# Repair by quarters: four flagged groups of 32 rows from four lists in one pass

**Profiler page.** One profiled execution on the slowest core, in us unless ns is written; L12 is line 12 of the kernel. 1 busy time (PEld: TensorE's weight loads), 2 busy tenths in 40 slices (PEclk: granted clock), 3 DMA queues, 4 the chain that ended last, 5 costly groups with the idle time before them and its releaser, 6 DMA issues. The chain is left out here.

```text
span 3076.1 us, 68491 instructions
## 1 busy us (share of the span) xinstructions
PE 2563.7 (83%) x18828; PEld 1639.5 (53%) x18829; DVE 2582.5 (84%) x18309; ACT 1848.6 (60%) x2384; POOL 1749.2 (57%) x3806
## 2 busy tenths in 40 slices
PE   7846988888888888888888888834563999999998
PEld 4522444444444444444444444422453999999998
DVE  5748999999999999999999999948563777777774
ACT  2215998989989899898998899821120222222222
POOL 1006888888888888888888888800062121121112
PEclk9877999999999999999999999965666999999999
DMA  6972121211212112121121211012243222222221
GB/s 189 260 191 68 39 68 31 68 40 31 68 39 68 31 43 65 31 69 39 37 62 40 68 31 48 22 33 57 66 134 110 67 68 55 71 57 64 60 46 17
DMA packets 135625, 204.02 MB, mean 66 GB/s; under 512 B 26704, under 2 KB 101712, under 8 KB 132176
## 3 DMA queue, kind: packets, MB, share of 16 engines
q1 hardware_dynamic: 109008, 169.15, 20.2%
q0 software_dynamic: 17920, 29.52, 4.6%
q10 hardware_dynamic: 8320, 1.05, 0.2%
HBM read 132.23 MB, written 69.50 MB: 66 GB/s over the span
## 5 line engine op out<-in xcount | busy, mean ns | idle before, releaser
L600 DVE MAX8 a_cand<-a_sc 128x8 f32<-128x43 f32 (+1 forms) x12288 | 1573.3, 197 | 50.4 <-ACT a_sc L539 50.2
L539 ACT COPY a_sc<-a_ps_s 128x1024 f32<-128x1024 f32 x512 | 520.9, 1017 | 158.2 <-PE a_ps_s L441 155.5
L550 ACT ACTIVATE a_pT<-a_ps_e 128x1024 f32<-128x1024 f32 x512 | 522.1, 1020 | 88.3 <-PE a_ps_e L462 85.1
L458 PE MATMUL a_ps_e<-a_floor,a_onesb 128*128 128x384 bf16 x1024 | 336.8, 329 | 199.8 <-ACT a_pT L550 197.3
L1477 POOL DMA_INDIRECT out<-e_y,e_xin x80 | 123.9, 1549 | 609.1 <-ACT e_y L1602 579.0
L532 ACT ACTIVATE a_side<-a_sc,a_next_under 128x1024 bf16<-128x1024 f32 x384 | 445.8, 1161 | 2.6 <-POOL a_next_under L719 2.4
L460 PE MATMUL a_ps_e<-a_big,a_side 128*128 128x128 bf16 x4096 | 394.4, 218 | 0.0
L462 PE MATMUL a_ps_e<-a_qs,a_ks 99*128 99x512 bf16 x1024 | 390.8, 382 | 0.0
L460 PEld LDWEIGHTS a_ps_e<-a_big,a_side 128*128 128x128 bf16 x4096 | 313.3, 97 | 145.2 <-issue 0.6
L494 PE MATMUL a_ps_o<-a_pT,a_vs 128*32 128x512 f32 x2048 | 368.7, 601 | 1.1 <-ACT a_pT L550 1.1
L1534 PE MATMUL e_ps_gu<-e_xh,e_wl 128*128 128x256 f32 x1280 | 361.8, 283 | 5.0 <-DVE e_xl L1613 5.0
(11 more groups left out here) (213 smaller groups left out, 5277.2 us busy)
## 6 DMA issues: line engine op xcount, KB each, us to landing
scr_v<-p_vp SPq DMA_DIRECT2D x32, 512.0 KB, 6.0
a_vs<-scr_v SPq DMA_DIRECT2D x32, 512.0 KB, 5.7
a_mask<-in_mask SPq DMA_DIRECT2D x32, 512.0 KB, 6.8
scr_k<-p_kp SPq DMA_DIRECT2D x96, 128.0 KB, 2.4
a_ks<-scr_k SPq DMA_DIRECT2D x32, 384.0 KB, 4.6
a_qs<-scr_q SPq DMA_DIRECT2D x192, 64.0 KB, 5.1
scr_disp<-a_blank SPq DMA_DIRECT2D x16, 650.0 KB, 8.1
e_xin<-scr_disp SPq DMA_DIRECT2D x40, 260.0 KB, 2.7
```

Source lines behind the costliest of these rows:

```text
L458: nc.tensor.matmul(ps_e[:, i * S + OWN * P:(i + 1) * S], onesb[:], floor[:], start=True, stop=False)
L539: nc.scalar.copy(sc[:, T % SCORES, :], ps_s[:]).then_inc(copied, 1)
L550: nc.scalar.activation(pT[:, 2 * n:2 * n + 2, :].rearrange("p k q -> p (k q)"), ps_e[:], ACT.Exp).then_inc(expd, 1)
L600: ins = nc.vector.max(c[:, 8 + n:8 + n + 7 * CH + 1:CH], sc[:, T % SCORES, pl.cut[n]:pl.cut[n + 1]])
```

**Starting point.**

| what | us |
|---|---|
| median of three runs | 3082.75 |
| lowest and highest run | 3081.56, 3084.01 |
| span of the profiled execution, first to last instruction | 3076.1 |
| repair in it: first instruction (2022.18) to first instruction of routing (2177.97) | 155.8 |
| busy over the span: TensorE, VectorE, ScalarE, GpSimd | 2563.7, 2582.5, 1848.6, 1749.2 |

**Computes.**

```python
# sixteen heads; q, k, v from the normalised x and from the context
scores = jnp.einsum('bhqd,bhkd->bhqk', q, k) / jnp.sqrt(DK)
scores = jnp.where(mask[:, None] == 0, NEG, scores)
vals, idx = jax.lax.top_k(scores, 32)          # the 32 best of 1024 keys, per row
p = jax.nn.softmax(vals, axis=-1)
ctx = the 32 chosen rows of v, weighted by p
x = x + tanh(g_xattn) * (ctx @ Wo.T + bo)
x = x + tanh(g_ffn) * moe(layernorm(x))        # eight experts, two for each token
```

**Patch.** The flags are now made for quarters of tiles, 32 rows each. Attention counts into 64 rows of PSUM instead of 16 (one for each quarter of each of 16 tiles). Repair makes four lists, one for each quarter, on partitions 0, 32, 64 and 96; the number of passes is the number of flags in the longest list. A pass takes one entry of each list: each engine that loads or writes reads four tile numbers, and the four quarters stand side by side on the 128 partitions. Where a list is shorter, its entry is tile 0. q is loaded once for each quarter and spread to its six terms by a matmul and a copy; the product with v gives rows on the partitions, so that the output needs no transposition.

```diff
+        self.QUADS = 4
+        self.QR = P // self.QUADS
...
# attend
-                    mm = nc.tensor.matmul(ps_c[0:TILES, :], row_of[:, i, :], side[:, T % SIDES, h * 512:(h + 1) * 512],
+                    mm = nc.tensor.matmul(ps_c[0:QUADS * TILES, :], row_of[:, i * QUADS * TILES:(i + 1) * QUADS * TILES], side[:, T % SIDES, h * 512:(h + 1) * 512],
...
-                nc.scalar.activation(counts[:], ps_c[0:TILES, :], ACT.Copy, accum_out=lows[:, I:I + 1]).then_inc(summed, 1)
+                nc.scalar.activation(counts[:], ps_c[0:QUADS * TILES, :], ACT.Copy, accum_out=lows[:, I:I + 1]).then_inc(summed, 1)
...
# repair: a tile number, read by an engine
-            tile = eng.value_load(flagged_tiles[0:1, bass.ds(i, 1)], min_val=0, max_val=NT - 1)
-            return tile // TILES, tile % QT, tile % TILES // QT
+            return eng.value_load(flagged_tiles[QR * c:QR * c + 1, bass.ds(i + 1, 1)], min_val=0, max_val=NT - 1)
...
# SyncE
-            sp.dma_start(flat[:], lows[:]).then_inc(in_flat, 16)
-            def tile(I, t, j):
-                take(sp, free)
-                for term, part, n in pl.q_spans:
-                    sp.dma_start(q[term * DK:(term + n) * DK, :], ...
-                for term, part, n in pl.k_spans:
-                    sp.dma_start(k[term * DK:(term + n) * DK, :], ...
-                sp.dma_start(mask[:], ...
+            sp.wait_ge(flat_zeroed, 1)
+            for c in range(QUADS):
+                sp.dma_start(flat[QR * c:QR * c + 1], lows[c * TILES:(c + 1) * TILES, :]).then_inc(in_flat, 16)
+            def load(i):
+                take(sp, free)
+                for c in range(QUADS):
+                    tile = tile_at(sp, i, c)
+                    I, t, j = tile // TILES, tile % QT, tile % TILES // QT
+                    sp.dma_start(qu[:, c, :], ...
+                    for term, part, n in pl.k_spans:
+                        sp.dma_start(k[term * DK:(term + n) * DK, c, :], ...
+                    sp.dma_start(mask[rows_of[c]], ...
...
# TensorE
+            pe.wait_ge(number_ready, 1)
+            nc.tensor.matmul(ps_o[0:1, 0:P], number[:], ident[:], start=True, stop=True).then_inc(number_turned, 1)
...
-                    mm = nc.tensor.matmul(ps_s[:, h * 512:(h + 1) * 512], q[:], k[:, h * 512:(h + 1) * 512],
-                                          start=True, stop=True)
+                nc.tensor.matmul(ps_q[0:KR, 0:P], spread[:], qu[:].rearrange("r c n -> r (c n)"), start=True, stop=True
+                                 ).then_inc(q_spread, 1)
+                take(pe, q_sb)
+                    for c in range(QUADS):
+                        mm = nc.tensor.matmul(ps_s[rows_of[c], h * 512:(h + 1) * 512], q[:, rows_of[c]],
+                                              k[:, c, h * 512:(h + 1) * 512], start=True, stop=True, tile_position=(0, QR * c))
...
-                    mm = nc.tensor.matmul(ps_o[0:VW, :], v[:, c, :], exT[:, c * P:(c + 1) * P],
+                    mm = nc.tensor.matmul(ps_o[:, 0:QUADS * VW], exT[:, c * P:(c + 1) * P], v[:, :, c, :],
...
-                take(pe, out_sb)
-                nc.tensor.transpose(ps_u[:, 0:VW], outT[:], ident[0:VW, 0:VW]).then_inc(out_turned, 1)
...
# ScalarE: the load of v
-                act.dma_start(v[:], ...
+                for c in range(QUADS):
+                    tile = tile_at(act, i, c)
+                    act.dma_start(v[:, c], ...
...
# VectorE: the number of passes, and the write
-            link(V.tensor_reduce(number[:], bad[:], AX_X, ALU.add))
-            link(V.tensor_copy(total[:], number[:]))
+            V.tensor_reduce(number[:], bad[:], AX_X, ALU.add).then_inc(number_ready, 1)
+            dve.wait_ge(number_turned, 1)
+            link(V.max(most[:], ps_o[0:1, 0:P]))
+            link(V.tensor_copy(total[:], most[0:1, 0:1]))
...
-                V.tensor_copy(outT[:], ps_o[0:VW, :]).then_inc(out_sb, 1)
-                link(V.reciprocal(rden[:], ps_u[:, DK:DK + 1]))
-                link(V.tensor_scalar(attn[:, (I // G) * QT + t, bass.ds((I % G) * (HG * DK) + j * DK, DK)], ps_u[:, 0:DK], rden[:], None, ALU.mult))
+                link(V.reciprocal(rden[:], ps_o[:, DK:DK + 1]))
+                for c in range(QUADS):
+                    tile = tile_at(dve, i, c)
+                    rows = rows_of[c]
+                    ins = V.tensor_scalar(attn[rows, (tile // (G * TILES)) * QT + tile % QT,
+                                               bass.ds((tile // QT % (G * HG)) * DK, DK)],
+                                          ps_o[rows, VW * c:VW * c + DK], rden[rows, :], None, ALU.mult)
+                link(ins)
```

More of the change, by code:

```diff
@@ L313, in attend @@
     SIDES = 12
+    QUADS = pl.QUADS
     END = NT + 15
@@ L345, in attend @@
         rden = sb("a_rden", [P, 2, QT])
-        row_of = sb("a_row_of", [P, TILES, TILES], BF16)
+        row_of = sb("a_row_of", [P, TILES * QUADS * TILES], BF16)
         mask = sb("a_mask", [P, 2, S2], I32)
         sign = sb("a_sign", [P, S2], BF16)
-        counts = sb("a_counts", [TILES, 512])
+        counts = sb("a_counts", [QUADS * TILES, 512])
         attn, lows, nonzero, odd = keep["attn"], keep["lows"], keep["nonzero"], keep["odd"]
@@ L430, in _ @@
         def _(pe):
-            pe.wait_ge(consts, 10 + TILES)
+            pe.wait_ge(consts, 10 + QUADS)
             def scores(T):
@@ L697, in _ @@
             nc.gpsimd.tensor_copy(identb[:], ident[:]).then_inc(consts, 1)
-            for i in range(TILES):
-                nc.gpsimd.memset(row_of[:, i, i:i + 1], 1.0).then_inc(consts, 1)
+            for c in range(QUADS):
+                pool.wait_ge(consts, 10 + c)
+                ends = (c * TILES, c * TILES + (TILES - 1) * (QUADS * TILES + 1) + 1)
+                nc.gpsimd.memset(row_of[pl.QR * c:pl.QR * (c + 1), ends[0]:ends[1]:QUADS * TILES + 1], 1.0).then_inc(consts, 1)
             def to_sides(T):
@@ L790, in repair @@
     G, TILES, KB, HG, DK, VW, KR, S2, QT = pl.G, pl.TILES, pl.KB, pl.HG, pl.DK, pl.VW, pl.KR, pl.S2, pl.QT
+    QUADS, QR = pl.QUADS, pl.QR
     NT = pl.ITER * TILES
+    KU = 3 * DK
     attn, lows, nonzero, odd = keep["attn"], keep["lows"], keep["nonzero"], keep["odd"]
@@ L796, in repair @@
         sem = lambda name: ctx.enter_context(nc.semaphore(name))
-        ones = sb("g_ones", [P, 1])
+        blocks = sb("g_blocks", [P, P])
         ident = sb("g_ident", [P, P])
[L800 to L805, removed]
-        total = sb("g_total", [1, 1], I32)
[L807 to L810, removed]
+        spread = sb("g_spread", [KU, KR], BF16)
+        countup = sb("g_countup", [P, NT])
+        flat = sb("g_flat", [P, TILES, pl.ITER])
+        bad = sb("g_bad", [P, NT])
+        mask_bad = sb("g_mask_bad", [P, pl.TT])
+        number = sb("g_number", [P, 1])
+        eight = sb("g_eight", [P, 8])
+        most = sb("g_most", [1, 8])
+        total = sb("g_total", [1, 1], I32)
+        flagged_tiles = sb("g_flagged", [P, NT + 1], I32)
+        qu = sb("g_qu", [KU, QUADS, QR], BF16)
+        q = sb("g_q", [KR, QUADS * QR], BF16)
+        k = sb("g_k", [KR, QUADS, S2], BF16)
+        v = sb("g_v", [P, QUADS, KB, VW])
         mask = sb("g_mask", [P, S2], I32)
@@ L817, in repair @@
         exT = sb("g_exT", [P, S2])
-        outT = sb("g_outT", [VW, P])
         rden = sb("g_rden", [P, 1])
@@ L821, in repair @@
         ps_t = [psum(f"g_ps_t{i}") for i in range(2)]
-        ps_o = psum("g_ps_o", P)
-        ps_u = psum("g_ps_u", VW)
+        ps_o = psum("g_ps_o")
+        ps_q = psum("g_ps_q")
+        zeroed = sem("g_zeroed")
+        flat_zeroed = sem("g_flat_zeroed")
         made = sem("g_made")
@@ L829, in repair @@
         sums_ready = sem("g_sums_ready")
+        number_ready = sem("g_number_ready")
+        number_turned = sem("g_number_turned")
         flags_ready = sem("g_flags_ready")
@@ L834, in repair @@
         in_flat = sem("g_in_flat")
-        in_pe = sem("g_in_pe")
-        in_dve = sem("g_in_dve")
+        in_q = sem("g_in_q")
+        in_k = sem("g_in_k")
+        in_mask = sem("g_in_mask")
+        q_spread = sem("g_q_spread")
+        q_sb = sem("g_q_sb")
         scored = sem("g_scored")
@@ L843, in repair @@
         out_ready = sem("g_out_ready")
-        out_sb = sem("g_out_sb")
-        out_turned = sem("g_out_turned")
         block = ctx.enter_context(nc.Block())
+        rows_of = [slice(QR * c, QR * (c + 1)) for c in range(QUADS)]
         def number_of(eng):
@@ L850, in number_of, with tile_at @@
             return eng.value_load(total[0:1, 0:1], min_val=0, max_val=NT)
-        def tile_at(eng, i):
-            tile = eng.value_load(flagged_tiles[0:1, bass.ds(i, 1)], min_val=0, max_val=NT - 1)
-            return tile // TILES, tile % QT, tile % TILES // QT
+        def tile_at(eng, i, c):
+            return eng.value_load(flagged_tiles[QR * c:QR * c + 1, bass.ds(i + 1, 1)], min_val=0, max_val=NT - 1)
         def flagged(eng, body):
@@ L861, in flagged @@
                 with eng.Fori(0, n) as i:
```

(157 more changed lines are left out.)

**After the run.** Change in run time: +334.3%.

The changed kernel takes 13392.47 us (median of four runs, 13352.15 to 13424.42) against 3082.15 us for the kernel before (the median of four runs too; 3082.75 us above is that of the first three). The ratio is 4.3433, 95% interval 4.3343 to 4.3522. The kernel is slower by 10310 us.

The account below looks back on a forecast made before the run. Repair runs alone on the path to the end, limited by VectorE, about 145 us. Three passes: 24 + 2 x 19 + 27 + 5 = 94 us, so 51 us less: 3032 us, range 3010 to 3062 us.

Parts of the forecast that it names:

- The number of passes: Repair's loop: after the change it would equal the longest of the four lists, three or four entries instead of eight tiles.
- The guess of one bad row for each flagged tile: Repair's lists: eight flags in 512 tiles look like one bad row each, spread by chance over four quarters.
- the likeliest case of the prediction: Repair's longest list has three entries, in about half of the cases, giving 3032 us.
- The price of a pass and of the stage: Repair: a pass at 19 us instead of 15.6; the stage 94 us with three passes, against 145 before.
- The first load: Repair, from the list of tiles to the first selection: 24 us, against 11.9 us before.
- the tail: Repair, from the last selection to the last write: 27 us, against 24.3 us before.
- preparation: Repair, ahead of the passes: making four lists costs 5 us more.
- the saving of repair: Repair as a whole: 51 us less with three passes, 32 us less with four.
- the four writes on VectorE: Repair's pass: four result writes cost about 4 us; today's one takes 0.23 us behind 0.81 us of idling.
- the loads on SyncE: Repair's pass: 20 descriptors issued instead of 10, at 0.35 to 0.6 us each, with register work between them.
- That term: Attention's count matmuls: they keep their 512 columns, so no change in time was expected there.
- The way to the other side: Repair: several quarters of each tile flagged, eight passes remain, 189 us, time 3127 us; slower by over 0.2% had chance 0.07.

**Why the prediction was wrong.**

**The number of passes.** The prediction took 3032 us, in a range of 3010 to 3062, from the sentence that the number of passes is the longest of the four lists, as the description of the change has it too. That step failed. The code takes the maximum over 128 partitions, of which four hold a list. On the other 124 the flag array holds its filler, 0, which is compared with the right count and found unlike it for every tile. So the kernel makes 512 passes of 19.90 us instead of eight of 15.6 us, and 64 steps of list making of 2.35 us instead of one. Of the 10310 us by which it is slower, the passes are 10061 us and the list some 150 us. The cause is shown twice: with the filler alone set to the right counts, the changed kernel makes 3 passes and takes 3068.8 us; with the filler then left at 0 for 128 of the 512 tiles, it makes 128 passes and takes 5600.6 us. Both were to be read in the full diff, a fill with 0 on 128 partitions ahead of four loads of one partition each, and the maximum over `0:P`. The prediction followed the four rows that are loaded, not the 124 that are not.

**The guess of one bad row for each flagged tile.** The prediction took eight flagged tiles for eight bad rows, spread by chance over the quarters. With the filler right the longest list has three entries, the likeliest case of the prediction. That fits the guess and does not show it: no run counts the flags in the four lists.

**The price of a pass and of the stage.** The prediction put a pass at 19 us; measured are 19.90 in the long loop and 19.3 as the mean of the two steps of the three-pass kernel. The first load was put at 24 us and took 19.2; the tail was put at 27 us and takes 33.5; preparation was put 5 us above that of before and is 3.6 us above (13.5 against 9.9 us, up to the last write of the list). The tail is longer because two rounds of four writes stand in it, 6.25 and 6.24 us with the reciprocal ahead of them, where the kernel before has two single writes of 1.2 us each. The errors cancel, which is luck: the saving of repair was put at 51 us for three passes, and with the right filler it is 50.5 us (105.3 us against 155.8 us).

**What makes a pass dearer.** It was put down to the four writes on VectorE and to the loads on SyncE. Here is one pass of the changed kernel, from its timeline:

```profile
5007.72 1.34 DVE L1064 COPY_PREDICATED g_s<-g_mask,g_ps_s 128x1024 f32<-128x1024 int32 x1 [0.24 <-PE g_ps_s L958]
...
5018.45 0.17 DVE L1084 RECIPROCAL g_rden<-g_ps_o 128x1 f32<-128x1 f32 x1 [0.19 <-remote]
...
5019.68 5.83 ACTq L992 DMA_DIRECT2D g_v<-scr_v  x4
5020.19 0.22 DVE L1088 TENSOR_SCALAR attn<-g_ps_o,g_rden 32x16 f32 x1 [1.56 <-issue]
...
5021.53 0.23 DVE L1088 TENSOR_SCALAR attn<-g_ps_o,g_rden 32x16 f32 x1 [1.13 <-issue]
...
5023.11 0.23 DVE L1088 TENSOR_SCALAR attn<-g_ps_o,g_rden 32x16 f32 x1 [1.35 <-issue]
...
5024.46 0.24 DVE L1088 TENSOR_SCALAR attn<-g_ps_o,g_rden 32x16 f32 x1 [1.12 <-issue]
...
5025.63 0.26 ACT L984 CAST g_q<-g_ps_q 96x128 bf16<-96x128 f32 x1 [13.72 <-PE g_ps_q L952]
```

From the start of the reciprocal to the end of the last write 6.25 us pass, of which the writes are 0.92 us. The rest is the reciprocal (0.17 us) and idle time labelled "issue", in which the engine waits for nothing that the profile shows. In the program a tile number is read there from the list and an address worked out from it. The rows of VectorE's queue show this work, for all 2048 writes (shortest, median and longest time in ns):

```profile
L870 DVEq TENSOR_LOAD <-g_flagged x2048: 299/327/549, 2274.1 to 12447.1; - x187
L870 DVEq FUSED_REGOPS  x4096: 53/130/205, 2274.0 to 12447.4; - x196
L1088 DVEq FUSED_REGOPS  x4096: 197/256/325, 2274.7 to 12448.0; - x196
```

One read of a tile number and two register operations at each of the two lines make some 1.10 us for a write by their medians, close to the shortest idle time above, 1.12 us. The prediction put the four writes at some 4 us; with the idle time ahead of them they take 6.1 us. The kernel before has one such write, 0.23 us behind 0.81 us, and 1.2 us from the reciprocal's start to its end. The difference is 5.0 us; the output's copy and the wait for it fall away and make up for a part, so that a pass is 4.3 us longer (19.90 against 15.6 us).

The loads lie close behind the writes. In the steady pass VectorE hardly waits for the scores: 0.24 us ahead of the selection at 5007.72 us, and 89.0 us in all 512 passes, 19.1 us of it ahead of the first. What the scores wait for there is ScalarE and not SyncE: ScalarE issues the four loads of v until 5025.51 us, and the copy of q that the scores need stands behind them in its program. It begins 0.12 us after them, at 5025.63 us, and so it does in every pass between 2300 and 12400 us (0.11 to 0.13 us); the scores begin 0.27 us after its end (median of these passes). And the first step of the loop, in which VectorE has nothing to write yet, takes 18.75 us in the kernel with the right filler (selections at 2095.39 and 2114.14 us), with 5.54 us of waiting for the scores, whose loads SyncE issues until 2111.90 us. So cheaper writes alone would not bring a pass back to 15.6 us; measured by that step they would save some 1 us at most (an estimate, 19.9 - 18.8). No run has the writes or the loads made cheaper.

**Attention.** The prediction expected no change, since the counting matmuls keep their 512 columns of data. That term was put at nothing and measures some 41 us: attention ends 41.6 us later in the changed kernel, and the kernel before with only the counting weights widened from 16 to 64 columns takes 40.7 us more (3119.3 against 3078.6 us). With 32 columns it takes 3081.1 us, no measurable difference. The streamed columns were the same, and the granted clock was 1.00 at both widths; what was lost is the overlap of the counts with their neighbours, products that fill 32 columns of the array or fewer. In rows of TensorE the neighbours begin 0.01 us after the first count where it is 32 wide, and 0.55 us after it where it is 64 wide. A shared range of output rows does not explain this: the count of 64 writes rows 0 to 63 of its tile, and one of the neighbours, the turning of the peaks, writes rows 96 to 98 of another and begins late all the same, by 0.54 us. The Trainium skill, "TensorEngine Tiling (Array Packing)", section "Key Properties", says that different tiles can run matmuls in parallel, and that a change of the tiling mode drains the engine. The trace agrees on the first point by those 0.01 us; that 64 columns cost by a drain, and not only by the overlap, no run here shows by itself. Had the number of passes been right, this term alone would have put the time, 3068.8 us, outside the range: four fifths of what repair saves are lost in attention.

**The way to the other side.** The prediction saw a slower kernel in eight passes, 3127 us, from lists as long as before. It took eight, the number of flagged tiles, as the most there could be; the code has no such bound, only the 512 tiles.

**What to carry to other kernels.**

A loop count that is worked out on the chip is part of the cost: before the price of a pass is estimated, follow every partition that enters the count, the ones that nothing writes above all, and ask what their filler means to the comparison. Where the count is a maximum over partitions, the filler has to be the value that flags nothing. And a matmul whose weights get wider is not free because its data stay as long: look at what runs beside it in the queue.

**What the runs showed of the hardware that was not expected.**

- Count matmuls of 16 or 32 weight columns overlap with products of 32 columns that stand behind them in the queue; at 64 columns they do not (0.01 to 0.02 us from the first count to the product behind it, against 0.55 us). Over 512 tiles that was 40.7 us, with the granted clock at 1.00 in both cases.
- Four small writes at addresses from registers cost VectorE 6.25 us with the reciprocal ahead of them, 0.92 us of it the writes. Reading one tile number into a register takes 0.33 us of it (median of 2048 rows), and each of the four register operations behind a write's address 0.13 or 0.26 us. In the same loop the four rounds of load issue for one pass take SyncE some 13.7 us (from 5010.57 us to 5024.26 us), against the 4.9 us of the kernel before (from 2075.83 us to 2080.71 us); in the steady pass it is hidden behind VectorE's work, and in the first step, which has no writes, it is not: that step takes 18.75 us.
